# A Mamba2 block with an int8 feed-forward: the last half step's norms on other engines, quarter products, loops unrolled

**Trace summary.** How to read it: one execution, slowest core, us unless ns; L and a number is a source line. 1 busy time by engine, 2 the same in 40 slices (tenths; PEclk the granted TensorE clock), 3 DMA queues, 4 the chain that set the end, 5 groups by cost and what they waited for, 6 DMA issues and landing times. The chain is left out here.

```text
span 1937.4 us, 33856 instructions
## 1 busy us (share of the span) xinstructions
PE 1840.6 (95%) x11560; PEld 1419.7 (73%) x11560; DVE 1455.9 (75%) x1751; ACT 988.6 (51%) x2216; POOL 1208.3 (62%) x947
## 2 busy tenths in 40 slices
PE   6599999999999999999999999999999999788996
PEld 5477777777777777777777777777777777566885
DVE  6877787777776776777677777777777777795778
ACT  5365555555555545555555455555555555432431
POOL 3485757667666667666757667666667766743533
PEclk9799999999999999999999999999999999988998
DMA  3322222122212222222222222212222223101211
GB/s 107 116 93 72 86 77 82 70 81 75 78 56 86 77 80 73 77 86 66 82 77 86 66 82 65 93 50 87 77 85 67 77 80 114 51 22 55 79 35 44
DMA packets 55546, 145.80 MB, mean 75 GB/s; under 512 B 11841, under 2 KB 17089, under 8 KB 51266
## 3 DMA queue, kind: packets, MB, share of 16 engines
q1 hardware_dynamic: 55362, 143.46, 22.4%
HBM read 138.03 MB, written 5.25 MB: 74 GB/s over the span
## 5 line engine op out<-in xcount | busy, mean ns | idle before, releaser
L711 DVE SCALAR_TENSOR_TENSOR xch<-psum,cw,xch 128x1023 f32<-128x1023 f32 x180 | 229.8, 1277 | 185.9 <-ACT xch L535 185.9
L557 ACT ACTIVATE abc<-abc,tabs 128x128 f32<-128x128 f32 x1024 | 312.7, 388 | 46.5 <-POOL abc L429 46.5
L964 PE MATMUL psum<-xt_h,unit_wh 128*128 128x512 f32 x656 | 259.8, 396 | 17.4 <-DVE bc L711 10.0
L964 PE MATMUL psum<-xt_h,unit_wl 128*128 128x512 f32 x656 | 258.5, 394 | 0.0
L964 PE MATMUL psum<-xt_l,unit_wh 128*128 128x512 f32 x656 | 258.4, 394 | 0.0
L479 POOL TENSOR_TENSOR xdec<-xtok,tabs 128x512 f32<-128x512 f32 x112 | 130.6, 1166 | 181.9 <-ACT xtok L562 181.9
L483 POOL TENSOR_TENSOR xdt<-xtok,tabs 128x512 f32<-128x512 f32 x128 | 183.8, 1436 | 82.6 <-ACT xtok L562 82.6
L895 DVE TENSOR_TENSOR abc<-abc,gb 128x1024 f32<-128x1024 f32 x128 | 182.6, 1426 | 41.7 <-ACT gb L565 20.4
L964 PE MATMUL psum<-out_wh,zt_h 128*128 128x512 f32 x512 | 213.5, 417 | 0.0
L964 PE MATMUL psum<-gate_wh,xt_h 128*128 128x512 f32 x512 | 212.6, 415 | 0.7 <-ACT gb L565 0.7
L1109 PEld LDWEIGHTS psum<-xdt,abc 128*64 128x64 f32 x4096 | 130.5, 138 | 100.3 <-issue 86.4
(11 more groups left out here) (172 smaller groups left out, 4135.8 us busy)
## 6 DMA issues: line engine op xcount, KB each, us to landing
abc<-acs_scratch SPq DMA_DIRECT2D x128, 512.0 KB, 3.8
unit_raw<-w_unit SPq DMA_DIRECT2D x79, 256.0 KB, 2.6
raw<-w_out SPq DMA_DIRECT2D x16, 1026.0 KB, 6.6
raw<-w_gate SPq DMA_DIRECT2D x16, 1024.0 KB, 4.9
f_raw<-w_unit SPq DMA_DIRECT2D x20, 256.0 KB, 2.6
down_raw<-w_down SPq DMA_DIRECT2D x11, 256.0 KB, 2.8
acc<-x SPq DMA_DIRECT2D x2, 1024.0 KB, 6.7
tables_scratch<-xch SPq DMA_DIRECT2D x1, 2048.0 KB, 10.3
```

The lines of the kernel that those rows point to most:

```text
L557: last = act.activation(abc[c % 2][:, h, :], abc[c % 2][:, h, :], ACT.Exp, bias=tabs[half][:, 0, c, h:h + 1])
L711: dve.scalar_tensor_tensor(dst[:, j:TOK], prod[:, 0:TOK - j], w[:, 3 - j:4 - j], dst[:, j:TOK], ALU.mult, ALU.add).then_inc(sem["tap"], 1)
L964: mm = pe.matmul(dst, a, b, start=(i == 0), stop=(i == n - 1))
```

**Old kernel.**

| | us |
|---|---|
| median of 3 runs | 1934.9 (1934.87 to 1936.64) |
| the profiled execution's own time | 1939.17 |
| span of its trace | 1937.4 |
| TensorE, VectorE, ScalarE, GpSimd busy in the span | 1840.6, 1455.9, 988.6, 1208.3 |

**Task.**

```python
x = hidden_states                                   # (1, 1024, 512)
x = x + layernorm(mamba2(layernorm(x)))             # 128 heads of 64, 8 groups, state 128, chunks of 128 tokens
x = x + layernorm(ffn(layernorm(x)))

# mamba2: in_proj, causal conv of 4 taps, silu, chunked scan, then
y = y * rsqrt(mean(y * y) + eps) * norm_w
return (y * silu(gate)) @ out_proj_w.T

# ffn, with inner width 1376
inter_q = trunc(clip(silu(xf @ w_gate.T) * (xf @ w_up.T) * 128, -128, 127))   # xf = x / 128
return trunc(clip(inter_q @ w_down.T * 128, -128, 127))
```

**Modification.** In the last half step the scaling of the first norm (mix) and of the second norm go from VectorE to ScalarE, as a scale and a bias; GpSimd computes the bias (shift = -mean * rstd) and makes the residual addition. Of the last two chunks, the first norm and the addition stay on VectorE. Each engine does this work behind the scan's own work of the slot. The second norm's transposes stand behind the output projection, and the statistics run by other offsets. The last z transpose no longer waits for the accumulation. Of the first feed-forward tile, the first three quarters of the tokens (a half and a quarter, for both units) are multiplied before the scan's block ends, where it was the first half. The loops over groups and tiles are written out.

```diff
+SPREAD = NCH - 2
 ...
         def groups(eng, group):
-            group(0, True, False)
-            with eng.Fori(1, GROUPS - 1) as g:
-                group(g, False, False)
-            group(GROUPS - 1, False, True)
+            for g in range(GROUPS):
+                group(g, g == 0, g == GROUPS - 1)
 ...
-            def finish_pool(c):
-                for k, ready, done, src, dst in ((c - 2, "fin_veps", "fin_rstd", veps, rstd), (c - 3, "fin_veps1", "fin_rstd1", veps2, rstd2)):
-                    if 0 <= k < NCH:
-                        pool.wait_ge(sem[ready], k + 1)
-                        pool.tensor_tensor(dst[:, k:k + 1], src[:, k:k + 1], mhalf[:, k:k + 1], ALU.pow).then_inc(sem[done], 1)
+            def first_scale(k):
+                pool.wait_ge(sem["fin_veps"], k + 1)
+                pool.tensor_tensor(rstd[:, k:k + 1], veps[:, k:k + 1], mhalf[:, k:k + 1], ALU.pow).then_inc(sem["fin_rstd"], 1)
+                if k < SPREAD:
+                    pool.wait_ge(sem["fin_rstd"], k + 1)
+                    pool.tensor_scalar(shift[:, 0, k:k + 1], mv[:, k, 0:1], rstd[:, k:k + 1], -1.0, ALU.mult, ALU.mult
+                                       ).then_inc(sem["fin_shift"], 1)
+
+            def second_scale(k):
+                pool.wait_ge(sem["fin_veps1"], k + 1)
+                pool.tensor_tensor(rstd2[:, k:k + 1], veps2[:, k:k + 1], mhalf[:, k:k + 1], ALU.pow).then_inc(sem["fin_rstd1"], 1)
+                pool.wait_ge(sem["fin_rstd1"], k + 1)
+                pool.tensor_scalar(shift[:, 1, k:k + 1], mv2[:, k, 0:1], rstd2[:, k:k + 1], -1.0, ALU.mult, ALU.mult
+                                   ).then_inc(sem["fin_shift1"], 1)
+
+            def add_input(k):
+                pool.wait_ge(sem["fin_mix"], k + 1)
+                if k == 0:
+                    pool.wait_ge(sem["fin_x"], 16)
+                pool.tensor_tensor(x1[:, k, :], x1[:, k, :], acc[:, k, :], ALU.add).then_inc(sem["fin_x1"], 1)
 ...
-                        if last and half == 1:
-                            finish_pool(c)
 ...
+                        if last and half == 1 and c >= 2:
+                            first_scale(c - 2)
+                            if c >= 3:
+                                second_scale(c - 3)
+                            add_input(c - 2)
 ...
-            for c in range(NCH, NCH + 3):
-                finish_pool(c)
+            second_scale(SPREAD - 1)
+            first_scale(NCH - 2)
+            first_scale(NCH - 1)
+            second_scale(NCH - 2)
+            second_scale(NCH - 1)
 ...
-            def finish_act(c):
-                k = c - 4
-                if 0 <= k < NCH:
-                    act.wait_ge(sem["fin_xnt"], k + 1)
-                    act.activation(xt_h[:, :, k * CHUNK:(k + 1) * CHUNK],
-                                   p_fin(k).rearrange("p (k n) -> p k n", k=KT), ACT.Copy).then_inc(sem["fin_xth"], 1)
+            def input_high(k):
+                act.wait_ge(sem["fin_xnt"], k + 1)
+                act.activation(xt_h[:, :, k * CHUNK:(k + 1) * CHUNK],
+                               p_fin(k).rearrange("p (k n) -> p k n", k=KT), ACT.Copy).then_inc(sem["fin_xth"], 1)
+
+            def mix(k):
+                act.wait_ge(sem["fin_shift"], k + 1)
+                act.activation(acc[:, k, :], acc[:, k, :], ACT.Identity, bias=shift[:, 0, k:k + 1], scale=rstd[:, k:k + 1]
+                               ).then_inc(sem["fin_mix"], 1)
+
+            def second_norm(k):
+                act.wait_ge(sem["fin_shift1"], k + 1)
+                if k >= 2:
+                    act.wait_ge(sem["fin_xnt"], k - 1)
+                act.activation(bc_next[:, k % 2, 0:DIM], x1[:, k, :], ACT.Identity, bias=shift[:, 1, k:k + 1],
+                               scale=rstd2[:, k:k + 1]).then_inc(sem["fin_xn"], 1)
 ...
-                            finish_act(c)
+                        if last and half == 1 and c >= 2:
+                            mix(c - 2)
+                        if last and half == 1 and c >= 3:
+                            second_norm(c - 3)
 ...
+                        if last and half == 1 and c >= 3:
+                            input_high(c - 3)
 ...
             groups(act, group)
-            square(SLOTS - 1)
             act.wait_ge(sem["outp"], SLOTS - 1)
             z_high(SLOTS - 1)
-            for c in range(NCH, NCH + 4):
-                finish_act(c)
+            square(SLOTS - 1)
+            for k in range(SPREAD - 1, NCH):
+                second_norm(k)
+                input_high(k)
 ...
-            def second_norm(k):
-                dve.wait_ge(sem["fin_rstd1"], k + 1)
-                if k >= 2:
-                    dve.wait_ge(sem["fin_xnt"], k - 1)
-                dve.tensor_scalar(bc_next[:, k % 2, 0:DIM], x1[:, k, :], mv2[:, k, 0:1], rstd2[:, k:k + 1],
-                                  ALU.subtract, ALU.mult).then_inc(sem["fin_xn"], 1)
-
             def residual(k):
                 dve.wait_ge(sem["fin_rstd"], k + 1)
                 dve.tensor_scalar(acc[:, k, :], acc[:, k, :], mv[:, k, 0:1], rstd[:, k:k + 1],
                                   ALU.subtract, ALU.mult).then_inc(sem["fin_mix"], 1)
                 dve.wait_ge(sem["fin_mix"], k + 1)
-                if k == 0:
-                    dve.wait_ge(sem["fin_x"], 16)
                 dve.tensor_tensor(x1[:, k, :], x1[:, k, :], acc[:, k, :], ALU.add).then_inc(sem["fin_x1"], 1)
+
+            def second_stats(k):
 ...
-                            finish_dve((second_norm, c - 3), (residual, c - 2))
                         if not start:
                             add_out(n - 1, (c - 1) % NCH, first and n <= NCH)
-                        if last and half == 1:
-                            finish_dve((first_stats, c - 1), (input_low, c - 4))
+                        if last and half == 1 and c < NCH - 1:
+                            if c >= 1:
+                                first_stats(c - 1)
+                            if c >= 2:
+                                second_stats(c - 2)
+                            if c >= 4:
+                                input_low(c - 4)
+                        if last and half == 1 and c == NCH - 1:
+                            input_low(c - 4)
             groups(dve, group)
-            dve.wait_ge(sem["outp"], SLOTS - 1)
             z_low(SLOTS - 1)
+            first_stats(NCH - 2)
+            second_stats(SPREAD - 1)
+            input_low(NCH - 4)
             add_out(SLOTS - 1, NCH - 1, False)
-            for c in range(NCH, NCH + 4):
-                finish_dve((first_stats, c - 1), (residual, c - 2), (second_norm, c - 3), (input_low, c - 4))
+            first_stats(NCH - 1)
+            residual(NCH - 2)
+            second_stats(NCH - 2)
+            input_low(SPREAD - 1)
+            residual(NCH - 1)
+            second_stats(NCH - 1)
+            input_low(NCH - 2)
+            input_low(NCH - 1)
 ...
-            def half_ffn_unit(u):
+            def ffn_unit_part(u, tokens):
                 no = LAST_UNIT + 1 + u
                 pe.wait_ge(sem["unit_l"], no + 1)
                 pe.wait_ge(sem["gate_silu"], SLOTS)
-                product(psum[:, 2 * u, :], [((unit_wh[no % 2][:, k, :], unit_wl[no % 2][:, k, :]),
-                                             (xt_h[:, k, 0:512], xt_l[:, k, 0:512])) for k in range(KT)])
+                pe.wait_ge(sem["fin_xtl"], tokens.stop // CHUNK)
+                bank = psum[:, 2 * u:2 * u + 2, :].rearrange("p b n -> p (b n)")
+                product(bank[:, tokens], [((unit_wh[no % 2][:, k, :], unit_wl[no % 2][:, k, :]),
+                                           (xt_h[:, k, tokens], xt_l[:, k, tokens])) for k in range(KT)])
 ...
-            def finish_pe(c):
-                k = c - 4
-                if 0 <= k < NCH:
-                    pe.wait_ge(sem["fin_xn"], k + 1)
-                    if k >= NCH // 2:
-                        pe.wait_ge(sem["y"], SLOTS)
-                    if k >= 2:
-                        pe.wait_ge(sem["fin_xtl"], k - 1)
-                    for i in range(KT):
-                        mm = pe.transpose(p_fin(k)[:, i * 128:(i + 1) * 128], bc_next[:, k % 2, i * 128:(i + 1) * 128], ident[:, :])
-                    mm.then_inc(sem["fin_xnt"], 1)
+            def input_transpose(k):
+                pe.wait_ge(sem["fin_xn"], k + 1)
+                if k == NCH // 2:
+                    pe.wait_ge(sem["yoff_e"], 7 * HSTEPS)
+                if k > NCH // 2:
+                    pe.wait_ge(sem["y"], SLOTS)
+                if k >= 2:
+                    pe.wait_ge(sem["fin_xtl"], k - 1)
+                for i in range(KT):
+                    mm = pe.transpose(p_fin(k)[:, i * 128:(i + 1) * 128], bc_next[:, k % 2, i * 128:(i + 1) * 128], ident[:, :])
+                mm.then_inc(sem["fin_xnt"], 1)
 ...
-                        if last and half == 1:
-                            finish_pe(c)
                         if not start:
```

(57 more changed lines are left out.)

**Predicted.** TensorE was taken to bound most of the kernel and VectorE the last half step; 11.5 us there, 6 behind the scan and 3 for the loops, about 20.5 us saved, gave 1914.5 us, range 1906 to 1925.

**Effect.** The kernel now needs 1.5% less time.

| | before | after |
|---|---|---|
| median, us | 1935.64 (4 runs, 1934.87 to 1936.64) | 1906.42 (4 runs, 1905.67 to 1908.61) |
| ratio, 95% interval | | 0.9851 [0.9834, 0.9868] |
| the profiled execution's own time, us | 1939.17 | 1907.05 |
| span of its trace, us | 1937.4 | 1905.3 |
| instructions in the span | 33856 | 31317 |

29.2 us were gained; 20.5 were forecast. The two traces can be cut at the same events: the first decay product of the scan (slot 0), of slots 16 and 112, that of the third and of the eighth chunk of the last half step, and the first gating product of the feed-forward. These are the busy times by stretch, first of the kernel before and then of the changed one. Columns: stretch, its length, busy time (and instructions) of TensorE, its weight loads, VectorE, ScalarE and GpSimd, the granted clock, the DMA engines' share, GB/s.

What follows compares the result with a forecast made beforehand.

Steps and rivals of the forecast that it cites:

- the term for the loops: At the edges of the group and tile loops: TensorE's five idle pieces cost 4.5 us, writing the loops out returns 3.
- the last half step's slots: Last half step of the scan: work taken off VectorE saves about 2.2 us on each of five to six chunks, 11 to 12.
- what lies behind them: Behind the scan: last z transpose without its 3.2 us wait, and quarter products shortening the end, together 6 us.
- a period of 10.3 us: Last half step: time per chunk expected with three engines near 10 us, against about 12.5 us before.
- What was to make it slower: Last half step: GpSimd's shifts cost as much as powers and delay ScalarE's token copies; chunk 14 us, about 1942 us; slower 0.05.
- the wait that the prediction counted: Behind the scan: the last z transpose's wait for the accumulation, 3.2 us, expected to go.
- The prediction's two cautions: Behind the scan: the down_raw transfer hides most of the shorter last product; the third quarter's products precede the last transpose.

**Why the prediction was right in its direction and too small in its gain.**

The main cause of the gain is the written-out loop over the groups, 15 to 16 of the 29.2 us; the second is the work that left VectorE, about 14 (9.0 + 6.9 - 1.6, from the trace). With the loops written out, the wait for the accumulation in place and the first tile in halves, moving the norms' work and its order took the kernel from 1922.63 to 1907.33 us. The loops alone, put back into the changed kernel, cost 17.7 us (1924.11 against 1906.42), and written out alone in the kernel before they brought 12.9 (1935.57 to 1922.63); in the traces, whose middle of the scan repeats within about 1 us, it is 15.4 to 16.5 us.

The forecast was 1914.5 us in a range of 1906 to 1925, and the measured 1906.42 lies 0.4 us inside its end. That it lies inside is luck: the term for the loops was 12 to 13 us too small, and the terms for the last half step's slots and for what lies behind them, together 3 us too large, made up for a part of it.

**The slots of the last half step: predicted 11 to 12 us, measured 9.0.** The mechanism was right. The prediction took 2.8 us a chunk off VectorE, found three engines then near 10 us, and forecast a period of 10.3 us. The five slots went from 62.43 to 53.39 us, 10.7 each; in the other kernels profiled they took 51.9 to 53.4 us with the last half step changed and 62.0 without. TensorE is the limit there now, busy 51.28 of 53.39 us, and VectorE no longer is (47.38). The size was a little off: five slots lie between these two events, not "five to six", and each saved 1.8 us where 2.2 was forecast. On GpSimd the addition took 1.34 us where 1.06 was counted. What was to make it slower, shifts as dear as the powers, didn't come: GpSimd's two shifts took 0.28 and 0.48 us.

**Behind the scan: predicted 6 us, measured 6.9 before the feed-forward and 1.6 given back in it; the size was right, the reason wrong.** The prediction put it down to the last z transpose, which no longer waits for the accumulation (3.2 us), and to the quarter products. With both undone the kernel took 1907.33 us, the same. The gain comes from VectorE again. Before, a second norm, a scaling, a residual addition and the second norm's statistics stood in VectorE's order between the gated output (zg) that the last z transpose reads and the accumulation (acc) it waits for. Behind that wait TensorE was granted the lower of its two clocks (1.2 GHz), and the first products of the feed-forward started 0.43 us apart:

```profile
1735.76 0.69 DVE L730 TENSOR_TENSOR zg<-y,zg 128x512 f32<-128x512 f32 x1
1739.14 0.68 DVE L742 TENSOR_TENSOR acc<-acc,psum 128x512 f32<-128x512 f32 x1
1743.06 0.63 PE L964 MATMUL psum<-xt_h,unit_wh 128*128 128x512 f32 x1
1743.49 0.63 PE L964 MATMUL psum<-xt_h,unit_wl 128*128 128x512 f32 x1
```

In the changed kernel the accumulation follows at once, and the same products start 0.23 us apart:

```profile
1708.86 0.69 DVE L766 TENSOR_TENSOR zg<-y,zg 128x512 f32<-128x512 f32 x1
1709.47 0.68 DVE L778 TENSOR_TENSOR acc<-acc,psum 128x512 f32<-128x512 f32 x1
1711.67 0.39 PE L1001 MATMUL psum<-xt_h,unit_wh 128*128 128x512 f32 x1
1711.89 0.39 PE L1001 MATMUL psum<-xt_h,unit_wl 128*128 128x512 f32 x1
```

With the wait for the accumulation put back, it costs 0.35 us where it cost 3.23: the wait that the prediction counted did go, but by VectorE's shorter work and not by the new order. Of the 6.9 us 2.9 are that wait, and some 2.4 the clock: from the first of these twelve products to the product behind them it was 5.19 us and is 2.81. The clock's part differs from run to run: with only the loops written out the wait was 2.94 us, about half of the twelve products ran at the lower clock, and the stretch took 35.82 us instead of 37.43. The prediction's two cautions held. The third quarter's products put the last transpose 2.1 us later: it starts 23.77 us behind the eighth chunk's decay product, and 21.63 without them. And the transfer of down_raw hides most of the shorter last product: TensorE has the tanh's product ready at 1731.7 us, but the tanh starts at 1733.47, behind that transfer's cast. TensorE then waits 3.2 us for the next tile's weights and is granted the lower clock behind that wait: from 1737.43 to 1740.83 us its 512-column products start 0.43 us apart instead of 0.23, which gives the 1.6 us back.

**The loops: predicted 3 us, measured about 16. This is the step that failed.** The prediction read one row, TensorE's five idle pieces "issue" at the loop's edges, 4.5 us, and took that for the loops' price. It missed two things that the trace of before had. First, at each return VectorE stops longer than TensorE (2.9 to 4.2 us against 0.6 to 1.2). At one return, in the kernel before:

```profile
505.75 0.49 PE L964 MATMUL psum<-xt_h,unit_wh 128*128 128x512 f32 x1 [1.22 <-issue]
509.40 1.92 DVE L895 TENSOR_TENSOR abc<-abc,gb 128x1024 f32<-128x1024 f32 x1 [3.85 <-issue]
```

and in the changed kernel, where neither engine was idle ahead of them:

```profile
500.32 0.39 PE L1001 MATMUL psum<-xt_h,unit_wh 128*128 128x512 f32 x1
501.42 1.21 DVE L919 TENSOR_TENSOR abc<-abc,gb 128x1024 f32<-128x1024 f32 x1
```

VectorE's five stops came to 17.4 us. A loop of three turns with two groups each, two returns instead of five, gave back 4.95 us of the 16.2 that the stretch from slot 16 to slot 112 lost with the loops put back. The Trainium skill's page "Advanced Engine Details and Errata", section "Control Flow Timing", gives some 51 ns for a branch and 108 ns for a compare and branch. The stops measured here are several times that, so a return is more than its branch, or the engine takes its next instructions up late; no run here tells which.

Second: inside the loop the convolution's weights had an address that depends on the turn, and ScalarE's first tap and VectorE's taps carried it. With the loops back and only these weights at a fixed place (the six groups then use the second group's weights), the stretch from slot 16 to slot 112 fell from 1244.47 to 1233.14 us: 11.3 of the 16.2 us. One tap shows how. In the kernel before:

```profile
460.12 0.40 PE L964 MATMUL psum<-xt_l,unit_wh 128*128 128x512 f32 x1
460.76 1.21 ACT L535 ACTIVATE xch<-psum,cw 128x1024 f32<-128x1024 f32 x1 [4.08 <-PE psum L964]
462.15 1.28 DVE L711 SCALAR_TENSOR_TENSOR xch<-psum,cw,xch 128x1023 f32<-128x1023 f32 x1 [3.56 <-ACT xch L535]
```

and in the changed kernel:

```profile
457.01 0.40 PE L1001 MATMUL psum<-xt_l,unit_wh 128*128 128x512 f32 x1
457.45 1.21 ACT L556 ACTIVATE xch<-psum,cw 128x1024 f32<-128x1024 f32 x1 [4.26 <-PE psum L1001]
458.69 1.28 DVE L747 SCALAR_TENSOR_TENSOR xch<-psum,cw,xch 128x1023 f32<-128x1023 f32 x1 [3.60 <-ACT xch L556]
```

From the product's end to ScalarE's tap it was 0.24 us and is 0.04; from there to VectorE's tap 0.18 and 0.03. The stretch has sixty such units, and over all of them the means are 0.25 and 0.06 us at ScalarE, 0.23 and 0.03 at VectorE; with the loops back and the weights at a fixed place they are 0.04 and 0.03. ScalarE's tanh behind the taps waited 118.3 us in 48 of them before and 100.1 us after, 0.38 us less each; its token copy comes after, and TensorE waits for that copy: the row "ACT xtok", 6.3 us in 18 waits, which names ScalarE and not the loop. The two rows of the kernel before:

```profile
ACT th_u L541 <- DVE xch L711: 118.3, 48, 2.9
PE psum L1010 <- ACT xtok L562: 6.3, 18, 0.6
```

The second is gone with the fixed weights, as with the loops written out. And not all of the loss shows as TensorE's idle time: of the 15.4 us, 10.8 were idle (11.48 of 1243.69 us against 0.67 of 1228.32), and 4.6 stood in its busy time, 1232.21 against 1227.65 us for the same 8065 products. The Trainium skill says in "Trainium Kernel Development and Optimization", section "Performance Expectations", that matmul busy time is a bad metric for how close a kernel is to roofline, since matmuls are pipelined. This trace agrees: the kernel before shows TensorE busy for 99% of the stretch (1232.21 of 1243.69 us), and 4.6 us of that went without one product less. The prediction had leaned on the idle time alone.

What stays open: the costs of a return and of the weights' address overlap, so they don't split exactly. The five returns left with fixed weights cost 4.8 us, but three fewer with the addresses kept saved 4.95, or 8.3 for five if all cost alike; so the addresses make some 8 to 11 of the 16.2 us and the returns 5 to 8. The work ahead of the scan, the same in all these kernels, took 97.1 to 101.3 us; a difference of single runs below some 4 us can come from there.

**What to carry to other kernels.**

Price a loop on every engine that runs it, not by the bottleneck's own idle rows: look at how long each engine stops at the return, and at each instruction in the body whose operand's address depends on the turn, by the delay between its input's end and its start. Where a wait names another engine, ask whether that engine was itself late because of the loop. And before a wait or an order of work gets the credit for a gain, see whether the work taken off the engine ahead of it has already made it short.

**What the runs showed of the hardware that was not expected.**

- An operand's address that depends on the loop's turn came with a delay of 0.20 us at a ScalarE operation and of 0.15 us at the VectorE operation behind it, in the pair shown, and of 0.19 and 0.20 us in the mean of sixty. Over these sixty units, each with one such operation of ScalarE and three of VectorE, fixed addresses made the stretch 11.3 us shorter.
- A return to the loop's head stopped VectorE for 2.9 to 4.2 us and TensorE for 0.6 to 1.2; the feed-forward's loop, of a much shorter body, gave nothing when it was written out (169.15 and 169.11 us).
- GpSimd's power over 128x1 elements took 0.58 us (first norm) and 0.55 us (second) in the changed kernel and 0.96 us before; the small multiplication behind it took 0.28 us for the first norm and 0.48 us for the second.
- The granted clock rises at another moment from run to run: of TensorE's first projection products, those that began 0.43 us apart in the kernel before (from 23.24 to 26.23 us) began 0.23 apart in the changed one, which alone put some 1.5 us between two stretches that do the same work.
